# Turning the hidden rows of 22 tiles on TensorE instead of VectorE

## What was changed

In the 22 tiles that have routing pieces beside them (t below `ROUTE_STEPS + 2`) TensorE makes the four 128x128 transposes of the hidden rows, behind the down products of the tile before. ScalarE's SiLU and VectorE's product write their rows permuted, so that columns of a block lie together. All later tiles are turned by VectorE as before, and the loops of ScalarE and TensorE are split for that.

```diff
--- before.py
+++ after.py
@@ -241,6 +241,12 @@
 
             return t // BT if live(t) and t % BT == 0 else None
 
+        def by_blocks(rows):
+            return rows.rearrange("p (k q i) -> p q k i", k=IB, q=QB)
+
+        def by_columns(rows):
+            return rows.rearrange("p (q k i) -> p q k i", k=IB, q=QB)
+
         def after(eng, s, n):
 
             if not isinstance(n, int) or n > 0:
@@ -703,7 +709,7 @@
                     act.wait_ge(s_down, it * 4 + (2 * n + c - 1))
                     act.activation(row_out_t[m][:, c * 512:(c + 1) * 512], bank[6 + c][:], ACT.Copy).then_inc(s_y, 1)
 
-            def tile(it, n, evict, behind_gate=None):
+            def tile(it, n, evict, behind_gate=None, turns=False):
                 t = it * 2 + n
                 first = isinstance(it, int) and it == 0
                 if not first:
@@ -715,7 +721,10 @@
                 act.wait_ge(s_hT, t)
                 if isinstance(t, int) and t == 0:
                     act.wait_ge(s_x1, 2 * TT)
-                act.activation(silu[:], bank[0][:], ACT.Silu).then_inc(s_silu, 1)
+                if turns:
+                    act.activation(by_blocks(silu), by_columns(bank[0]), ACT.Silu).then_inc(s_silu, 1)
+                else:
+                    act.activation(silu[:], bank[0][:], ACT.Silu).then_inc(s_silu, 1)
                 if behind_gate is not None:
                     behind_gate()
                 if not first:
@@ -734,9 +743,12 @@
                 act.wait_ge(s_hT, t + 1)
                 act.activation(hT_hi, v3(bank[5][:], 4, P), ACT.Copy).then_inc(s_hhi, 1)
 
-            tile(0, 0, unweighted, first_tile)
-            tile(0, 1, unweighted)
-            with act.Fori(1, SHT // 2) as it:
+            tile(0, 0, unweighted, first_tile, turns=True)
+            tile(0, 1, unweighted, turns=True)
+            with act.Fori(1, ROUTE_STEPS // 2 + 1) as it:
+                for n in range(2):
+                    tile(it, n, unweighted, turns=True)
+            with act.Fori(ROUTE_STEPS // 2 + 1, SHT // 2) as it:
                 for n in range(2):
                     tile(it, n, unweighted)
             act.wait_ge(s_meta, 16)
@@ -959,14 +971,18 @@
                         split_lo(0, range(PARTS), set_no * PARTS + PARTS)
                 v.wait_ge(s_silu, t + 1)
                 v.wait_ge(s_up, t + 1)
-                v.tensor_tensor(silu[:], bank[1][:], silu[:], ALU.mult).then_inc(s_h, 1)
+                if isinstance(t, int) and t < ROUTE_STEPS + 2:
+                    v.tensor_tensor(by_blocks(silu), by_columns(bank[1]), by_blocks(silu), ALU.mult).then_inc(s_h, 1)
+                else:
+                    v.tensor_tensor(silu[:], bank[1][:], silu[:], ALU.mult).then_inc(s_h, 1)
                 if behind_hid is not None:
                     behind_hid()
                 gathered_lo(t + 1)
                 if not early:
                     with v.If(last > 0):
                         split_lo(1, range(PARTS), set_no * PARTS + PARTS)
-                hidden_turned(t)
+                if not (isinstance(t, int) and t < ROUTE_STEPS + 2):
+                    hidden_turned(t)
                 if not early:
                     with v.If(ended > 0):
                         split_lo(2, range(PARTS), set_was * PARTS + PARTS)
@@ -1297,7 +1313,13 @@
                                         (hi[:, m, cols], lo[:, m, cols]), m == 0, m == IB - 1)
                     last.then_inc(s_down, 1)
 
-            def tile(it, n, behind_gate=None, behind_up=None, behind_hidden=None):
+            def hidden_turned(t):
+
+                pe.wait_ge(s_h, t + 1)
+                after(pe, s_hlo, t)
+                transposes(bank[5], silu, 0, s_hT)
+
+            def tile(it, n, behind_gate=None, behind_up=None, behind_hidden=None, turns=False):
                 t = it * 2 + n
                 first = isinstance(it, int) and it == 0
                 set_no = pe.value_load(tile_row[0:1, 0, bass.ds(t, 1)], min_val=0, max_val=NE - 1)
@@ -1337,15 +1361,18 @@
                 for h in range(2):
                     norm_turn(TT - 1, h)
 
-            tile(0, 0, lambda: logits(TT - 2), last_norm, lambda: logits(TT - 1))
-            tile(0, 1)
+            tile(0, 0, lambda: logits(TT - 2), last_norm, lambda: logits(TT - 1), turns=True)
+            tile(0, 1, turns=True)
             with pe.Fori(1, COUNT_PAIR) as it:
                 for n in range(2):
-                    tile(it, n)
-            tile(COUNT_PAIR, 0)
+                    tile(it, n, turns=True)
+            tile(COUNT_PAIR, 0, turns=True)
             count_picks()
-            tile(COUNT_PAIR, 1)
-            with pe.Fori(COUNT_PAIR + 1, SHT // 2) as it:
+            tile(COUNT_PAIR, 1, turns=True)
+            with pe.Fori(COUNT_PAIR + 1, ROUTE_STEPS // 2 + 1) as it:
+                for n in range(2):
+                    tile(it, n, turns=True)
+            with pe.Fori(ROUTE_STEPS // 2 + 1, SHT // 2) as it:
                 for n in range(2):
                     tile(it, n)
             pe.wait_ge(s_meta, 16)
```

## The computation

```python
x = x + xattn(layernorm(x), ctx_2048)          # quantised product, one per batch
h = layernorm(x)
scores = sigmoid(h @ router_w)                 # routing: groups, top 8, weights, sort
...
gate = ragged_dot(xs, w_gate, group_sizes)
up   = ragged_dot(xs, w_up, group_sizes)
down = ragged_dot(silu(gate) * up, w_down, group_sizes)
...
shared = silu(h @ sw_gate) * (h @ sw_up) @ sw_down
x = x + routed + shared
```

## The kernel as it stood

| what | value |
|---|---|
| median of 3 runs | 6206.94 us (6190.06 to 6209.35) |
| profiled execution, its span | 6205.24 us, 6203.7 us |
| TensorE busy | 6014.7 us (97%) |
| VectorE busy | 4071.0 us (66%) |
| VectorE's hidden transposes (L940) | 5344 of 323 ns, 1725.6 us |
| the chain that ended last | TensorE 87%, VectorE 6%, DMA 3% |

### One profiled run, no edit

How to read it: one execution, slowest core, us unless ns; L and a number is a source line. 1 busy time by engine, 2 the same in 40 slices (tenths; PEclk the granted TensorE clock), 3 DMA queues, 4 the chain that set the end, 5 groups by cost and what they waited for, 6 DMA issues and landing times.

```text
span 6203.7 us, 98330 instructions
## 1 busy us (share of the span) xinstructions
PE 6014.7 (97%) x26931; PEld 4976.4 (80%) x26933; DVE 4071.0 (66%) x8906; ACT 2020.1 (33%) x3511; POOL 3055.3 (49%) x2744
## 2 busy tenths in 40 slices
PE   5998899999999999999999999999999999999999
PEld 3887677878878888888888888888888888878887
DVE  7885778655556656676666666666676666676564
ACT  6774211222223223232322222223233333243222
POOL 6772001655145555555555555555555555555554
PEclk9999999999999999999999999999999999999999
DMA  3444422433355545576555555555576757577443
GB/s 122 165 152 136 108 61 50 91 78 65 65 102 104 106 65 107 104 145 106 107 104 107 103 108 105 106 105 106 105 147 114 138 111 140 103 152 138 65 65 61
DMA packets 310790, 655.01 MB, mean 106 GB/s; under 512 B 88447, under 2 KB 121217, under 8 KB 310721
## 3 DMA queue, kind: packets, MB, share of 16 engines
q0 software_dynamic: 155296, 322.67, 31.5%
q1 hardware_dynamic: 155424, 331.54, 22.2%
HBM read 441.39 MB, written 210.34 MB: 105 GB/s over the span
## 4 chain that ended last, share of the span: by engine, by line
PE 87%; DVE 6%; DMA 3%; issue 2%; ACT 1%; POOL 1%; DVEq 0%; SPq 0%; POOLq 0%; ACTq 0%
PE bank L1197 28%; PE bank L1199 28%; PE bank L1198 28%; DVE bank L940 2%; PE bank L1192 1%; DMA scr<-tokens 1%; DMA idx_g<-slots 1%; PE bank L1246 1%; DVE xT_lo L930 0%; DVE w_lo L776 0%; DMA scr<-tokens,idx_q 0%; DVE scr L925 0%; POOL scr L433 0%; DVE scr L1108 0%; SPq L261 0%
## 5 line engine op out<-in xcount | busy, mean ns | idle before, releaser
L1199 PE MATMUL bank<-w_hi,xT_lo 128*128 128x512 f32 x5856 | 2290.4, 391 | 0.0
L1197 PE MATMUL bank<-w_hi,xT_hi 128*128 128x512 f32 x5600 | 2195.5, 392 | 51.5 <-DVE xT_lo L930 44.3
L1198 PE MATMUL bank<-w_lo,xT_hi 128*128 128x512 f32 x5600 | 2189.4, 391 | 0.0
L940 DVE STREAM_TRANSPOSE bank<-silu 32x128 f32<-32x128 f32 x5344 | 1725.6, 323 | 77.8
L433 POOL DMA_INDIRECT scr<-tokens,idx_q x1088 | 1138.8, 1047 | 482.3 <-issue 241.1
L1199 PEld LDWEIGHTS bank<-w_hi,xT_lo 128*128 128x128 f32 x5856 | 1106.5, 189 | 232.3
L1197 PEld LDWEIGHTS bank<-w_hi,xT_hi 128*128 128x128 f32 x5600 | 1058.0, 189 | 279.8 <-issue 60.0
L1198 PEld LDWEIGHTS bank<-w_lo,xT_hi 128*128 128x128 f32 x5600 | 1058.1, 189 | 218.9
L1197 PE MATMUL bank<-w_hi,hT 128*128 128x512 f32 x2928 | 1145.3, 391 | 9.0 <-issue 4.5
L1198 PE MATMUL bank<-w_lo,hT 128*128 128x512 f32 x2928 | 1141.5, 390 | 0.0
L962 DVE TENSOR_TENSOR silu<-bank,silu 128x512 f32<-128x512 f32 x334 | 230.1, 689 | 1382.5 <-PE bank L1199 1296.5
(11 more groups left out here) (194 smaller groups left out, 4178.1 us busy)
## 6 DMA issues: line engine op xcount, KB each, us to landing
w_raw<-in_L_ffn_w_gate_dram SPq DMA_DIRECT2D x128, 512.0 KB, 10.2
w_raw<-in_L_ffn_w_up_dram SPq DMA_DIRECT2D x128, 512.0 KB, 15.2
w_raw<-in_L_ffn_w_down_dram SPq DMA_DIRECT2D x128, 512.0 KB, 8.5
scr<-tokens SPq DMA_DIRECT2D x64, 512.0 KB
out_dram<-row_out POOLq DMA_DIRECT2D x64, 512.0 KB, 14.2
scr<-tokens,idx_q POOLq DMA_INDIRECT x1088, 2.8
scr<-in_x_dram SPq DMA_DIRECT2D x32, 512.0 KB, 6.0
out_dram<-row_out SPq DMA_DIRECT2D x32, 512.0 KB, 8.4
```

The lines of the kernel that those rows point to most:

```text
L940: last = v.transpose(bank[5][q * QP:(q + 1) * QP, :].rearrange("p (k r j) -> p k r j", k=IB, r=QB)[:, :, r], silu[r * QP:(r + 1) * QP, q * ...
L1197: pe.matmul(dst, xs[0], ws[0], start=first, stop=False)
L1198: pe.matmul(dst, xs[0], ws[1], start=False, stop=False)
L1199: return pe.matmul(dst, xs[1], ws[0], start=False, stop=last)
```

## Timing with the edit

New time over old: 0.9966, so close to no change.

The changed kernel takes 6182.72 us (median of 9 runs, 6179.40 to 6191.38); the kernel before, 6204.55 us beside it (9 runs, 6190.06 to 6209.35). The ratio is 0.9966, with an interval of 0.9957 to 0.9974: some 21 us off. The profiled execution took 6182.72 us, with a span of 6181.2 us.

A forecast was written before the change was run, and what follows sets the result against it. The prediction took TensorE to bound the kernel. 20 us back in the numbering tiles and 5 ahead of the counting, less 9 for turns, gave about 16 us off: 6191 us, between 6179 and 6207.

The forecast's parts named there:

- About 20 of 21 us would come back in the numbering tiles: Four tiles with numbering pieces, 942 to 1050 us: 95 missing matmuls cost TensorE 21 us, of which 20 come back.
- VectorE's chain behind the product would shorten from 7.4 us to some 2: Where VectorE is behind, its chain after the product shortens so; a numbering tile's cycle goes from 21.8 to about 16.5 us.
- TensorE waits for VectorE at two places: Between about 650 and 1063 us, transposes cost time only in the four numbering tiles and ahead of the counting matmuls.
- Some 5 us would come back ahead of the counting matmuls: TensorE waits 7.32 us there for the low part of the hidden rows; 5 us of it come back.
- A turn costs TensorE 0.43 us, openly in 20 of 22 tiles, 9 us in all: Price of four transposes on TensorE per tile, 0.43 us from one group's start to the next instruction; 9 us.
- Where TensorE is the later engine nothing is gained: In such tiles VectorE sits until the down products and the turn are over, with slack to spare; no gain.
- The permuted writes cost nothing: The permuted writes of SiLU and product should cost no time.
- The stalls might stay: Slower case: VectorE, tied to the eviction, starts long pieces as late as before; 6230 us. Slower by over 0.3%: chance 0.07.
- The sum, 16 us off: Whole kernel: 25 us regained less 9 for the turns, about 16 us off, 6191 us.
- faster by over 0.3%: Outcome for the whole kernel's time, given chance 0.40, against 0.53 for within 0.3%.

## Looking back

### Why the prediction was right, and where its sizes were off

**The main cause is VectorE's time in the tiles with the 11.8 us numbering pieces.** Behind each of tiles 16 to 19 VectorE does such a piece of the routing, and TensorE waits for it. VectorE's chain per tile (piece, turn of the next rows, product, low part of the next rows, 16 block transposes of the hidden rows, their low part) was 21.8 us against TensorE's 16.32. One such cycle in VectorE's timeline of the kernel before, the piece cut, and the gate of TensorE that waits in it:

```profile
974.57 0.69 DVE L974 TENSOR_TENSOR hT<-bank,hT 128x512 fp32r<-128x512 f32 x1 [0.66 <-ACT hT L735]
975.18 2.08 DVE L1108 SCALAR_TENSOR_TENSOR scr<-scr 128x1024 f32<-128x1024 f32 x1
...
985.70 1.22 DVE L1111 TENSOR_REDUCE scr<-scr 128x32 f32<-128x1024 f32 x1
987.10 1.25 DVE L925 STREAM_TRANSPOSE scr<-scr 128x1024 f32<-128x1024 f32 x1 [0.18 <-DVE scr L1111]
988.26 0.65 DVE L962 TENSOR_TENSOR silu<-bank,silu 128x512 f32<-128x512 f32 x1
989.04 1.29 DVE L930 TENSOR_TENSOR xT_lo<-scr,xT_hi 128x512 fp32r<-128x512 f32 x2
```

```profile
990.47 0.79 PE L1197 MATMUL bank<-w_hi,xT_hi 128*128 128x512 f32 x1 [5.22 <-DVE xT_lo L930]
```

So the gates, the first matmuls of TensorE's tiles, came every 21.83 us; with the 5.37 us of transposes taken off VectorE they come every 16.8 to 17.5 us. Over the gates of tiles 18 to 22 that is 102.28 - 85.34 = 16.94 us. With only tiles 16 to 21 turned on TensorE the kernel took 6176.23 us against 6197.52 for the kernel before, a ratio of 0.9964, as much as the whole change (0.9966). With all 22 turned but 16 unused transposes put back on VectorE behind each of the four tiles with pieces, it took 6198.9 us, and the gates were 21.4 to 22.9 us apart again.

- *About 20 of 21 us would come back in the numbering tiles.* Right. The excess of those five gates over a pace of 16.32 us was 20.7 us; 3.7 us of it is left, of which five turns make 2.4. The rest lies ahead of the gates of tiles 18 and 20 (17.45 and 17.49 against 16.80), each the first of a pass of TensorE's loop. The trace puts the 0.39 and 0.43 us of idling there to no other engine, and the cause is not shown. The lower clock went with the stalls: 0.92 of full before, 1.00 after, and the first matmul of such a gate takes 0.49 us where it took 0.79.
- *VectorE's chain behind the product would shorten from 7.4 us to some 2.* Both sizes were too small, the difference was about right: from the end of the product to the end of the low hidden part it fell from 8.2 us (967.09 to 975.26) to 3.2 (963.85 to 967.01). The three times that the prediction named for the 7.4 add up to 6.7, and the low part of the next rows, 1.3 us, was left out.
- *TensorE waits for VectorE at two places.* These were the numbering tiles and the counting. It waited at more, among the tiles that the change touches: 2.22 us ahead of the gate of tile 1, 5.44 ahead of that of tile 2 and 1.10 ahead of that of tile 4. The first wait stayed (2.21) and the last went. Ahead of tile 2 nothing came back, since VectorE itself sits there for rows that arrive by DMA: 1.41 us before, 9.45 in the changed kernel, where TensorE then waits 6.19 us to turn tile 1.
- *Some 5 us would come back ahead of the counting matmuls, which wait behind tile 14 for its low hidden part.* Right. Their wait fell from 7.32 to 1.77 us, the gate behind them came 5.06 us sooner, and with tile 14 turned alone the stretch from the gate of tile 2 to that of tile 23 was 4.85 us shorter.
- *A turn costs TensorE 0.43 us, openly in 20 of 22 tiles, 9 us in all.* The size of one was a little too small: between tiles that wait for nothing it is 16.80 - 16.32 = 0.48 us, as the first gate matmul behind a turn is slower too (0.31 us to the start of the next one, where others take 0.23). That the price is paid openly was near the truth for this change: by tile 14 TensorE had lost 4.42 us with the twelve turns of tiles 2 to 13, and the counting wait gave none of it back: it is 1.77 us with or without them. With tiles 16 to 21 turned alone the stretch gained 15.58 us and with tile 14 alone 4.85, together 20.43 or 4.28 more than with all 22. It is otherwise only while VectorE still turns tile 14: with tiles 0 to 13 turned alone TensorE was 4.55 us later by tile 14, the counting wait shrank from 7.32 to 3.79 us, and 1.30 us were left of the loss.
- *Where TensorE is the later engine nothing is gained.* Right. VectorE there sits 4.5 us for the eviction (ScalarE's copy of the turned rows out of their bank), and the gates of tiles 7 to 14 are 0.48 us further apart.
- *The permuted writes cost nothing.* Right: the product takes 0.65 to 0.69 us and SiLU 0.60 us in both traces.
- *The stalls might stay, since VectorE is tied to the eviction behind the down products.* It did not come: when VectorE is late, down and turn are over soon after its product, and the low part starts 3.1 to 3.8 us after the product does (963.20 to 966.32, 980.01 to 983.76) where it had taken 8.1 (966.44 to 974.57).
- *The sum, 16 us off.* The stretch from the gate of tile 2 to that of tile 23 gained 16.15 us. The medians moved by 21.8 us (ratio 0.9966) and the profiled spans by 22.5; "faster by over 0.3%" had been given the lesser chance, 0.40. Of the spans' difference, 2.02 us lie ahead of the gate of tile 2 and 4.33 behind that of tile 23, where all kernels do the same work but for the turns of tiles 0 and 1; one wait of TensorE for rows near 1250 us was 7.28 us in the trace before and 3.77 after, and there too VectorE sat for the DMA (10.06 and 6.95 us). The span outside the stretch was 5820.7, 5814.3, 5807.1, 5818.3, 5810.1 and 5810.3 us in the traces of the kernel before, the changed one, those with tiles 16 to 21, 0 to 13 and 14 turned alone, and the one with the unused transposes, in no order that follows the number of turned tiles. The kernel before itself had a median of 6204.55 us in one set of runs and 6197.52 in another. The gain of 16.15 us lies at the edge of the measured interval (0.9974 is 16.1 us); whether a little of the rest belongs to the change is left open, and that the time came out 8 us below the forecast is not shown to be the change's doing.

The Trainium skill, page "VectorE: DVE Perf Modes", section "The three transpose paths", says that VectorE turns blocks of 32x32 only, where TensorE turns 128x128 at once. The traces agree in kind: 16 instructions of 32x128 and 5.37 us on the one, four and 0.48 us on the other.

### What to carry to other kernels

Moving work from a busy engine to the bounding one pays only in the stages where the bounding one waits for the busy one; list the distances of one recurring instruction (here the first gate matmul of a tile) and move the work in those tiles alone. Here six tiles were worth as much as 22. Turning tile 14 and tiles 16 to 21 alone was not run; the two parts add up to some 20 us off the stretch, an estimate from 15.58 and 4.85 us. A price paid just ahead of a wait can be nearly free while that wait stays, but not where the same change takes the wait away. Test a claim of freed time by filling that time again with unused work.

### What was not expected

- With tiles 0 to 13 turned alone, the twelve turns between the gates of tiles 2 and 14 cost 4.55 us there and only 1.30 us at the end of the stretch; with all 22 turned their price was not given back.
- The stages outside the stretch differed by 13.6 us (5807.1 to 5820.7) between profiled executions that do the same work there but for the turns of tiles 0 and 1, nearly as much as the change moved in it. A gain of this size is better read in the trace, stage by stage, than from the medians alone.
